# One PSUM bank and 512-column matmuls for one of three accumulation chains, with its strip of x A moved to other products

**Profiler page.** The page is one execution under the profiler, slowest core; times in us unless marked ns, Lnnn a source line. Parts: engine busy times, 40 slices in busy tenths (PEclk is TensorE's granted clock), DMA queues, the critical chain, the costliest instruction groups (busy, mean ns, idle before and its releaser), DMA issues.

```text
span 1629.2 us, 39863 instructions
## 1 busy us (share of the span) xinstructions
PE 1587.0 (97%) x12214; PEld 1537.4 (94%) x12214; DVE 971.6 (60%) x1637; ACT 746.3 (46%) x1691; POOL 329.6 (20%) x471
## 2 busy tenths in 40 slices
PE   4699999999999999999999999999999999999998
PEld 4599999999999999999999999999999999999998
DVE  7665665665655655655655655655655655655653
ACT  5244444444444444444444444444444444444443
POOL 4221121121121121121121121221221221221220
PEclk9899999999999999999999999999999999999999
DMA  4233333333333333333333333333333333333331
GB/s 162 82 137 110 117 114 107 117 118 106 116 120 106 114 122 106 112 124 105 113 124 104 114 124 102 116 121 104 116 118 106 115 116 110 112 116 113 109 126 72
DMA packets 91783, 185.06 MB, mean 114 GB/s; under 512 B 16586, under 2 KB 49764, under 8 KB 91772
## 3 DMA queue, kind: packets, MB, share of 16 engines
q1 hardware_dynamic: 91772, 184.92, 33.3%
HBM read 116.07 MB, written 68.79 MB: 113 GB/s over the span
## 4 chain that ended last, share of the span: by engine, by line
PE 96%; DVE 2%; DMA 1%; issue 0%; ACT 0%; SPq 0%; POOL 0%; DVEq 0%; POOLq 0%
PE bank L788 79%; PE bank L827 11%; PE bank L829 4%; PE bank L820 2%; DVE w_narrow L589 0%; DVE w_wide L589 0%; DVE raw_w L589 0%; DMA raw_w<-wt_dram 0%; DVE xs L589 0%; DMA scratch_v<-b_now 0%; DVE s_raw L589 0%; DVE s L592 0%; DVE u L693 0%; DVE raw_ab L715 0%; PE bank L881 0%
## 5 line engine op out<-in xcount | busy, mean ns | idle before, releaser
L788 PE MATMUL bank<-w_wide,xs 128*128 128x272 f32 (+1 forms) x6144 | 821.6, 287 | 23.9 <-POOL w_wide L340 15.8
L788 PEld LDWEIGHTS bank<-w_wide,xs 128*128 128x128 f32 x6144 | 785.6, 190 | 35.5 <-issue 15.7
L788 PE MATMUL bank<-w_narrow,xs 128*128 128x256 f32 x4608 | 593.8, 283 | 5.8 <-DVE w_narrow L589 5.8
L788 PEld LDWEIGHTS bank<-w_narrow,xs 128*128 128x128 f32 x4608 | 578.9, 191 | 17.2 <-issue 6.1
L827 PE MATMUL bank<-g,n_now 128*128 128x512 f32 x768 | 220.1, 395 | 0.2 <-DVE zt L589 0.2
L349 POOL TENSOR_TENSOR n_raw<-n_raw,ident 128x128 f32<-128x128 f32 x128 | 103.2, 825 | 441.3 <-DMA n_raw<-w_dram 441.3
L589 DVE TENSOR_TENSOR xs<-s_raw,xs 128x512 fp32r<-128x512 f32 x192 | 140.3, 731 | 79.7 <-ACT xs L405 79.6
L405 ACT ACTIVATE o_sb<-bank 128x512 f32<-128x512 f32 x256 | 152.5, 596 | 59.2 <-PE bank L829 59.2
L589 DVE TENSOR_TENSOR xs<-x_raw,xs 128x512 fp32r<-128x512 f32 x256 | 177.0, 691 | 3.5 <-ACT xs L405 3.5
L592 DVE TENSOR_TENSOR s_raw<-x_raw 128x512 f32<-128x512 f32 x64 | 44.5, 695 | 212.6 <-DMA x_raw<-xt_dram 212.6
L336 POOL TENSOR_TENSOR w_wide<-a_raw,w_wide 128x64 fp32r<-128x64 f32 x64 | 48.5, 758 | 602.4 <-ACT w_wide L405 602.4
(11 more groups left out here) (64 smaller groups left out, 922.8 us busy)
## 6 DMA issues: line engine op xcount, KB each, us to landing
x_raw<-xt_dram SPq DMA_DIRECT2D x128, 512.0 KB, 3.3
out_dram<-o_sb SPq DMA_DIRECT2D x128, 512.0 KB, 2.6
b_now<-scratch_b SPq DMA_DIRECT2D x384, 64.0 KB
a_raw<-at_dram SPq DMA_DIRECT2D x128, 64.0 KB, 2.3
n_raw<-w_dram SPq DMA_DIRECT2D x128, 64.0 KB, 1.9
raw_w<-wt_dram SPq DMA_DIRECT2D x4, 1024.0 KB, 7.3
b_now<-scratch_v SPq DMA_DIRECT2D x128, 12.0 KB
zt<-scratch_bias SPq DMA_DIRECT2D x128, 1.5 KB
```

The lines of the kernel that those rows point to most:

```text
L788: last = nc.tensor.matmul(banks[:, h, 0:width], xs[:, i, a, k, :], moving, start=(FIRST[i] and k == 0 and n == 0), stop=(k == KC - 1 and n ...
```

**Old kernel.**

- median of 3 runs: 1631.86 us (1629.55 to 1632.58)
- the profiled execution's own time: 1631.17 us
- its span: 1629.2 us
- mean granted TensorE clock: 0.994
- TensorE matmul busy: 1587.0 us (97%), 12214 instructions
- VectorE busy: 971.6 us (60%)
- ScalarE busy: 746.3 us (46%)
- GpSimd busy: 329.6 us (20%)
- DMA: 113 GB/s over the span
- chain that ended last: TensorE 96%, VectorE 2%, DMA 1%

**Reference program.**

```python
def _L0_cond_ref(x, subjects, weights, bias):
    out = jnp.einsum('bct,bcd->bdt', x, weights[subjects])
    return out + bias[subjects][:, :, None]

def _L1_cond_ref(x, W, A, Bm, scalings, adapter_idx):
    H = jnp.einsum('btd,od->bto', x, W)
    xa = jnp.einsum('btd,brd->btr', x, A[adapter_idx])
    delta = jnp.einsum('btr,bor->bto', xa, Bm[adapter_idx])
    return H + delta * scalings[adapter_idx][:, None, None]

x = x + _L0_cond_ref(x, itok_B_0_7, L0_cond_weights, fside_8xS_0)
x = x + _L1_cond_ref(x, L1_cond_W, L1_cond_A, L1_cond_Bm, L1_cond_scalings, itok_B_0_6)
```

**Patch.** Chain Y (products 1 and 5) gets one bank, and each pass of a chunk is one matmul of 512 columns instead of two of 256. A bank's 512 columns are then full, so product 1 carries no columns of A: product 0 carries the strips of both first slots (32 extra columns, in a tile of its own, `w_first`), and product 2 becomes wide (its stationary part is S2 = S1 - A11, so that product 0 and product 2 together give what product 1 gave). Product 0's second strip is kept from chain X instead of chain Y. The copy and the subtraction that split A are each done in two instructions instead of one. The stationary tile of ones for the column sums of the preparation has 16 columns instead of 80.

```diff
--- before.py
+++ after.py
@@ -44,11 +44,14 @@
     X, Y, Z = 0, 1, 2
     CHAIN = [X, Y, Z, X, Z, Y, Z]
     FIRST = [True, True, True, False, False, False, False]
-    WIDES = [0, 2, None, 1, None, None, 3]
-    NARROWS = [None, None, 0, None, 1, 2, None]
+    WIDES = [None, None, 1, 0, None, None, 2]
+    NARROWS = [None, 0, None, None, 1, 2, None]
 
 
     C11, C22, C12, C21 = 0, 1, 2, 3
@@ -67,7 +70,8 @@
         def sem(name):
             return ctx.enter_context(nc.semaphore(name))
 
-        w_wide = sb("w_wide", [P, 4, KC, 2, WIDE], F32R)
+        w_first = sb("w_first", [P, KC, 2, WIDE + RANK], F32R)
+        w_wide = sb("w_wide", [P, 3, KC, 2, WIDE], F32R)
         w_narrow = sb("w_narrow", [P, 3, KC, 2, HALF], F32R)
         xs = sb("xs", [P, N, 2, KC, C], F32R)
         x_raw = sb("x_raw", [P, 2, 2, KC, C], FP32)
@@ -83,10 +87,10 @@
         zt = sb("zt", [P, 2, D], F32R)
         ident = sb("ident", [P, P], FP32)
         index = sb("index", [1, 2, BATCH], I32)
-        ones = sb("ones", [P, 3, STACK], F32R)
+        ones = sb("ones", [P, 3, RANK], F32R)
         ca = sb("ca", [P, 1], FP32)
         s_col = sb("s_col", [P, 1], FP32)
-        ca_diag = sb("ca_diag", [P, STACK], FP32)
+        ca_diag = sb("ca_diag", [P, RANK], FP32)
         raw_ab = sb("raw_ab", [P, O], FP32)
 
 
@@ -99,6 +103,7 @@
 
         psum = [ctx.enter_context(nc.psum_tensor(f"bank{i}", [P, 2, 512], FP32)) for i in range(4)]
         BANKS = psum[0:3]
+        Y_BANK = psum[Y][:, 0, :]
         OUT = psum[3]
 
         index_loaded = sem("index_loaded")
@@ -194,16 +199,28 @@
 
         def pieces_of(i, part):
 
-            if WIDES[i] is None:
+            if NARROWS[i] is not None:
                 return [(w_narrow[:, NARROWS[i], :, part, :], 0, HALF)]
+            if i == 0:
+                t = w_first[:, :, part, :]
+                return [(t[:, :, 0:Q], 0, Q), (t[:, :, Q + 2 * RANK:WIDE + RANK], Q, Q)]
             t = w_wide[:, WIDES[i], :, part, :]
             return [(t[:, :, 0:Q], 0, Q), (t[:, :, Q + RANK:WIDE], Q, Q)]
 
-        def a_slots(part):
-            return w_wide[:, 0:3, :, part, Q:Q + RANK]
+
+        def first_slots(part):
+
+            return w_first[:, :, part, Q:Q + 2 * RANK].rearrange("p k (b r) -> p k b r", b=2)
+
+        FIRST_RAW = a_raw[:, 0:4:2].rearrange("p b k r -> p k b r")
+
+        def b_slots(part):
+
+            return w_wide[:, 0:2, :, part, Q:Q + RANK]
 
         def a4_slot(part):
-            return w_wide[:, 3, :, part, Q:Q + RANK]
+
+            return w_wide[:, 2, :, part, Q:Q + RANK]
 
         def of_chain(c):
             return BANKS[c][:, :, 0:Q]
@@ -337,7 +354,8 @@
 
             def low_a(j):
                 pool.wait_ge(a_hi, j + 1)
-                nc.gpsimd.tensor_tensor(a_slots(LO), a_raw[:, 0:3], plain(a_slots(HI)), ALU.subtract).then_inc(a_lo, 1)
+                nc.gpsimd.tensor_tensor(first_slots(LO), FIRST_RAW, plain(first_slots(HI)), ALU.subtract)
+                nc.gpsimd.tensor_tensor(b_slots(LO), a_raw[:, 1:3], plain(b_slots(HI)), ALU.subtract).then_inc(a_lo, 1)
 
             def difference_of_a(j):
                 pool.wait_ge(a_loaded, 32 * (j + 1))
@@ -439,7 +457,8 @@
                 act.wait_ge(a_loaded, 32 * (j + 1))
                 if type(j) is not int or j > 0:
                     act.wait_ge(done, N * (j - 1) + 4)
-                copy(a_slots(HI), a_raw[:, 0:3]).then_inc(a_hi, 1)
+                copy(first_slots(HI), FIRST_RAW)
+                copy(b_slots(HI), a_raw[:, 1:3]).then_inc(a_hi, 1)
 
             def high_a4(j):
                 act.wait_ge(a_diff, j + 1)
@@ -465,12 +484,12 @@
                 act.wait_ge(done, N * j + 1)
                 if not first:
                     act.wait_ge(g_lo, 4 * j)
+                copy(y_part[:, 0, :], BANKS[X][:, 0, Q + RANK:Q + 2 * RANK])
                 copy(quarters(s1[:, :]), of_chain(X)).then_inc(s1_ready, 1)
 
             def keep_s5(j):
                 act.wait_ge(done, N * j + 2)
-                copy(y_part[:, 0, :], BANKS[Y][:, 0, Q:Q + RANK]).then_inc(s5_ready, 1)
-                copy(quarters(s5[:, :]), of_chain(Y)).then_inc(s5_ready, 1)
+                copy(s5[:, :], Y_BANK).then_inc(s5_ready, 1)
 
             def high_c11(j):
                 act.wait_ge(done, N * j + 4)
@@ -628,7 +647,7 @@
             def make_c12(j):
                 dve.wait_ge(done, N * j + 6)
                 dve.wait_ge(u2_ready, j + 1)
-                plus(quarters(u2[:, :]), of_chain(Y), quarters(u2[:, :])).then_inc(c12_ready, 1)
+                plus(u2[:, :], Y_BANK, u2[:, :]).then_inc(c12_ready, 1)
 
             def make_c21(j):
                 dve.wait_ge(done, N * j + 7)
@@ -659,7 +678,7 @@
 
             def make_s15(j):
                 dve.wait_ge(s1_ready, j + 1)
-                dve.wait_ge(s5_ready, 2 * j + 2)
+                dve.wait_ge(s5_ready, j + 1)
                 plus(s5[:, :], s5[:, :], s1[:, :]).then_inc(s15_ready, 1)
 
             def make_t1(h):
@@ -778,14 +797,16 @@
 
                 banks = BANKS[CHAIN[i]]
                 for n, (a, b) in enumerate(PASSES):
-                    for h in range(2):
-                        if WIDES[i] is None:
-                            moving = w_narrow[:, NARROWS[i], k, b, Q * h:Q * (h + 1)]
-                            width = Q
-                        else:
-                            moving = w_wide[:, WIDES[i], k, b, (0, Q + RANK)[h]:(Q + RANK, WIDE)[h]]
-                            width = (Q + RANK, Q)[h]
-                        last = nc.tensor.matmul(banks[:, h, 0:width], xs[:, i, a, k, :], moving,
+                    if CHAIN[i] == Y:
+                        parts = [(Y_BANK, w_narrow[:, NARROWS[i], k, b, :])]
+                    elif NARROWS[i] is not None:
+                        parts = [(banks[:, h, 0:Q], w_narrow[:, NARROWS[i], k, b, Q * h:Q * (h + 1)]) for h in range(2)]
+                    else:
+                        moving = w_first[:, k, b, :] if i == 0 else w_wide[:, WIDES[i], k, b, :]
+                        left = Q + 2 * RANK if i == 0 else Q + RANK
+                        parts = [(banks[:, 0, 0:left], moving[:, 0:left]), (banks[:, 1, 0:Q], moving[:, left:left + Q])]
+                    for to, moving in parts:
+                        last = nc.tensor.matmul(to, xs[:, i, a, k, :], moving,
                                                 start=(FIRST[i] and k == 0 and n == 0), stop=(k == KC - 1 and n == 2), skip_group_check=True)
                 if k == KC - 1:
                     last.then_inc(done, 1)
@@ -807,7 +828,7 @@
                 if i == 4:
                     pe.wait_ge(u2_ready, j + 1)
                 if i == 5:
-                    pe.wait_ge(s5_ready, 2 * j + 2)
+                    pe.wait_ge(s5_ready, j + 1)
                 if i == 6:
                     pe.wait_ge(a4_lo, j + 1)
                     pe.wait_ge(c22_ready, j + 1)
@@ -851,7 +872,7 @@
                 for k in range(KC):
                     for part in (HI, LO):
                         for n, (piece, col, width) in enumerate(pieces_of(i, part)):
-                            nc.tensor.matmul(OUT[0:STACK, h, col:col + width], ones[:, value, :], piece[:, k, :],
+                            nc.tensor.matmul(OUT[0:RANK, h, col:col + width], ones[:, value, :], piece[:, k, :],
                                              start=(start and k == 0 and part == HI and n == 0), stop=False, skip_group_check=True)
 
             pe.wait_ge(cleared, 5)
@@ -878,7 +899,7 @@
             pe.wait_ge(ca_spread, 1)
             pe.wait_ge(b_scaled, 1)
             for h in range(2):
-                last = nc.tensor.matmul(OUT[0:STACK, h, :], ca_diag[:, :], raw_ab[:, HALF * h:HALF * (h + 1)], start=False, stop=True, skip_group_check=True)
+                last = nc.tensor.matmul(OUT[0:RANK, h, :], ca_diag[:, :], raw_ab[:, HALF * h:HALF * (h + 1)], start=False, stop=True, skip_group_check=True)
             last.then_inc(v_summed, 1)
             pe.wait_ge(v_lo, 1)
             z(0, E_)
```

**After the run.** The edit saved 0.69% of the run time.

The changed kernel takes 1619.84 us (median of 6 runs, 1619.62 to 1620.33), against 1631.61 us before (6 runs in the same session). The ratio is 0.9931, with a 95% interval of 0.992 to 0.9942: 11.8 us or 0.7% faster. The forecast was 1627.2 us with a range from 1621.5; the direction was right, and the gain was two and a half times as large as forecast.

A forecast was written before the change was run, and what follows sets the result against it. TensorE was taken to bound the kernel. Merge -0.14 and strip +0.065 gave -0.075 us per pair, -4.7 us (-0.3%) over 63 pairs, so 1627.2 us was predicted, range 1621.5 to 1632.0.

The forecast's parts named there:

- TensorE bounds the kernel, and its matmuls follow without a gap: Whole kernel: TensorE busy 97% of the span, 96% of it in the chain of waits; its waits lie in the start-up.
- The added work on VectorE, ScalarE and GpSimd: Extra copies on ScalarE and GpSimd: engines 46% and 20% busy, with products of about 2.9 us between producer and user.
- The merge gives 0.14 us per pair: Products 1 and 5: 24 matmuls of 512 columns replace 48 of 256, 5.74 - 5.58 = 0.16 us, taken as 0.14.
- The moved strip costs 0.065 us per pair: Products 0, 2, 3 and 6: 12 matmuls more get 16 columns, 0.04 to 0.085 us per pair, say 0.065.
- The later start of the first matmul is swallowed: Start-up: split subtraction on GpSimd may delay the first matmul some 0.8 us; the third product's wait for VectorE swallows it.
- A weight load before each 512-column matmul and writes that stay in one bank could cost 240 ns and eat the gain: Chain Y: 240 ns per matmul saves nothing, the strip costs 4 us, giving 1636 us; chance of slower 0.12.

**Why the gain was more than twice the forecast.**

The main cause of the measured 11.8 us: sending chain Y's two products as 24 matmuls of 512 columns instead of 48 of 256. With that alone undone, and everything else of the change kept, the kernel took 1635.15 us instead of 1619.84, so the merge is worth 15.3 us, 0.253 us in a pair of batches. The strip of x A in its new place costs 3.7 us (1635.15 against 1631.5 us of the kernel before). The difference of the two is the result.

Point by point, as the prediction had it:

- **"TensorE bounds the kernel, and its matmuls follow without a gap."** This held. The profiled span fell by 11.2 us while a pair fell from 24.507 to 24.320 us, and from 100 to 1600 us TensorE was never idle, before or after. The added work on VectorE, ScalarE and GpSimd cost nothing in the pairs.
- **"The merge gives 0.14 us per pair."** This is the step that failed. It measures 0.253 us. The price of a 512-column matmul came from the outputs' matmuls, where four took 0.93 us (232.5 ns each). By it the sum came to 0.16 us, and was then cut to 0.14 us for groups that run up to 235 ns. In place, chain Y's matmuls take 229 ns in product 5, which runs undisturbed, and 231.5 ns in product 1, between whose chunks the matmuls of the outputs stand. The pair of narrow ones takes 240.0 ns in product 5, where 239.2 was taken. A difference of 11 ns was thus read as 6: two rates that are each right to 2% give their difference to no better than half. Against the kernel with the merge alone undone, product 5 is 133 ns shorter, product 1 is 86, products 2 and 6 behind them are 17 together, and the outputs' matmuls are 17, which makes 253. The last two, 34 ns, fall on matmuls that the merge did not touch, and were not in the sum at all.
- **"The moved strip costs 0.065 us per pair."** This held: 0.067 us. The price of 16 more columns is not one number, though. Twelve more strips cost 5.6 ns each, while taking all 24 of chain Y's away gave 7.8 ns each (the kernel without them took 1607.74 us, 12.1 us less). By columns, (229 - 120) / 256 = 0.43 ns each, a strip is 6.8 ns; 0.42 ns is one cycle at 2.4 GHz, and the granted clock was 0.995 of full speed over the span.
- **"The later start of the first matmul is swallowed."** It was, but not where forecast: the third product did not swallow it. The first matmul came 1.1 us later, not 0.8. The third product still started 0.65 us late; the lag ended at 78 us, where TensorE waits for a DMA in both kernels.
- **"A weight load before each 512-column matmul and writes that stay in one bank could cost 240 ns and eat the gain."** They did not. With one bank but two matmuls of 256 columns the kernel took 1635.51 us, the same as with two banks (1635.15), so the bank neither helps nor hurts. And the 512-column matmuls, each with its new weight load, stand 229 to 231.5 ns apart, not 240.

Why two narrow matmuls take longer than one wide one is shown only in part. In the second half of product 5 the distances settle, at 120.0 ns for 256 columns and 227 ns for 512. The 256 columns between them take 107 ns, as 256 cycles at 2.4 GHz do, so 13 ns come on top of either matmul (an estimate), and there a merge saves one of them. But this is no fixed price. Elsewhere in the changed kernel 256-column matmuls that follow one of 272 take 117 ns, and chain Y's 512-column ones 224 to 236; and in the preparation, where weights of 16 columns are loaded in place of 128, half as many matmuls save nothing:

```profile
21.59 2.03 PE L875 MATMUL bank<-w_first,ones 128*16 128x256 f32 x16
23.45 2.91 PE L809 MATMUL bank<-w_narrow,xs 128*128 128x512 f32 x12
...
44.54 2.02 PE L875 MATMUL bank<-w_narrow,ones 128*16 128x512 f32 x8
46.40 2.90 PE L809 MATMUL bank<-w_narrow,xs 128*128 128x512 f32 x12
```

There 16 matmuls of 256 columns and 8 of 512 take 1.86 us from start to start alike. In the kernel before, where 80 weight columns were loaded in the same places, they took 1.88 and 1.84 us, 5 ns less for each two made one. Those are single stretches, and no run changed the weight loads of the pairs alone; so whether the second matmul or its weight load costs the time stays open.

The weight load does set a lower limit. With chain Y's passes sent as 384 + 128 columns a pass took 283 ns in place of 240 (1706.72 us), and the 128-column matmul took 109 ns of a steady one, the 108 ns from the start of one weight load of 128 columns to the next. The outputs' matmuls of 128 columns load only 80 weight columns, and stand 67 ns apart:

```profile
609.18 0.37 PE L841 MATMUL bank<-n_now,y 128*80 128x128 f32 x3
609.38 1.67 PE L809 MATMUL bank<-w_wide,xs 128*128 128x272 f32 x12
```

These 67 ns also show that 120 ns is not the pace at which a matmul and its weight load can be issued. At 120 ns, 256 columns leave room for a load that takes 108; widths between 128 and 256 were not run.

The Trainium skill, page "TensorE: Matmul & The Clock Gate", section "LDWEIGHTS (loading the stationary operand)", puts a weight load at its columns divided by 1.2, which is 107 ns for 128; the 108 ns of the trace with 384 + 128 columns agree. The same page's section "Back-to-back issue gap" gives columns / 2.4 + 2.5 ns as the isolated gap of a matmul at full clock, without the weight load, which would make 109 and 216 ns; this kernel, with a weight load for every matmul, shows 120 and 229 ns, and the measurement decides. By the page's 2.5 ns the merge would have been worth 0.06 us per pair (an estimate from that figure), a quarter of what it is.

What stays open: why 512-column matmuls take 224 to 238 ns within one kernel. Each place in a pair has its own distance, which repeats to about 1 ns from pair to pair, and the first six matmuls of product 1 and of product 5 have the same distances to 1 ns (232, 236, 228, 232, 231 and 227 ns); this speaks for the order of TensorE's own instructions and against the other engines, but no run varied either alone.

**What to carry to other kernels.**

Where TensorE loads 128 weight columns for each matmul and has no gaps, count matmuls as well as columns: here each merge of two 256-column matmuls into one of 512 gave 10.5 ns on average with what its neighbours gained, and 24 of them in a 24.6 us pair gave 1%. It was worth paying 16 extra columns in twelve other matmuls (0.067 us) to free a full bank for it. When a forecast is a small difference of two large rates, take both from the same surroundings and widen the range by the error of each rate times the number of instructions; and do not split a pass so that one part takes less time than the next weight load: 384 + 128 columns cost 18% more than 256 + 256.

**What the runs showed of the hardware beyond the forecast.**

- A 128-column matmul between others of 384 takes 109 ns, nearly as long as a 256-column one (120 ns): 283 ns per pass of 384 + 128, 240 ns for 256 + 256, with all else the same (1706.72 against 1635.51 us).
- A matmul's record can start before its columns do, as the same kernel's trace reads: in the steady rhythm records of 384 and 128 columns stand 226 and 60 ns apart, in that order, though a 384-column matmul that nothing held up took 177 ns.
- Writing the two halves of one PSUM bank in turn or two banks in turn makes no difference: all seven products agreed to the nanosecond in the average over 55 pairs.
- What a matmul takes depends on what stands before it. Against the kernel with the merge alone undone, product 6, unchanged itself, went from 2967 to 2954 ns, and the outputs' 512-column matmuls from 232.9 to 231.1 ns. Product 2, 24 matmuls of 256 columns in both, took 2858 ns in the kernel before and 2810 ns in the changed kernel without chain Y's strips. The cause is not shown.
